# One block of row maxima computed in the last pair of heads instead of the pair in front of it

### What does this kernel compute?

```python
qkv = x @ W_qkv                                  # x: normed and modulated, 16 heads of 64
q, k, v = jnp.split(qkv, 3, axis=-1)
...
attn = jnp.einsum('bqhd,bkhd->bhqk', q, k) * scale
attn = jax.nn.softmax(attn, axis=-1)
out = jnp.einsum('bhqk,bkhd->bqhd', attn, v).reshape(Bq, Tq, INNER)
return out @ W_out + b_out
```

### Which lines change?

The last unit that pair 6 made for pair 7, ("max", 1, 4) in the second slot of d = 7, becomes the first of pair 7's own, in the first slot of d = 0; the three others of pair 7 each move one slot back, so that the eighth unit of chunk 1 stands behind the scores of d = 1 instead of in front of them. Both batches do this. The order of the units among themselves and their banks stay.

```diff
+LAST_TAKES = 1
...
 def units_at(p, d):
...
-    units = [(p, u) for u in OWN_UNITS] + ([(p + 1, u) for u in NEXT_UNITS] if p < PAIRS - 1 else [])
+    left = LAST_TAKES if p == PAIRS - 2 else 0
+    units = [(p, u) for u in (NEXT_UNITS[-LAST_TAKES:] if p == PAIRS - 1 else [])] + [(p, u) for u in OWN_UNITS]
+    if p < PAIRS - 1:
+        units += [(p + 1, u) for u in NEXT_UNITS[:len(NEXT_UNITS) - left]]
     return units[2 * d:2 * d + 1], units[2 * d + 1:2 * d + 2]
```

### What did one profiled run look like?

One profiled execution on the slowest core, in us unless ns is written; L12 is line 12 of the kernel. 1 busy time (PEld: TensorE's weight loads), 2 busy tenths in 40 slices (PEclk: granted clock), 3 DMA queues, 4 the chain that ended last, 5 costly groups with the idle time before them and its releaser, 6 DMA issues.

```text
span 1074.9 us, 17480 instructions
## 1 busy us (share of the span) xinstructions
PE 1047.8 (97%) x6572; PEld 681.1 (63%) x6572; DVE 730.4 (68%) x1167; ACT 730.4 (68%) x862; POOL 662.1 (62%) x365
## 2 busy tenths in 40 slices
PE   7999999999999998999999999999999999999997
PEld 6765655565655553888786555555555555458986
DVE  6765666666657687876886556665757667677677
ACT  3377787777777789383256777777777777856434
POOL 2089798978888997000004878988878797821000
PEclk9999999999999999999999999999999999999999
DMA  5101001111001101201003020000110100020101
GB/s 172 40 30 59 32 31 31 39 32 40 20 30 31 30 21 60 89 1 49 21 1 108 31 69 31 31 21 30 30 31 21 30 30 32 21 87 3 41 1 40
DMA packets 29951, 41.52 MB, mean 39 GB/s; under 512 B 4102, under 2 KB 22956, under 8 KB 29868
## 3 DMA queue, kind: packets, MB, share of 16 engines
q1 hardware_dynamic: 29836, 40.39, 11.7%
q10 hardware_dynamic: 32, 0.01, 0.0%
HBM read 38.16 MB, written 2.23 MB: 38 GB/s over the span
## 4 chain that ended last, share of the span: by engine, by line
PE 87%; DVE 6%; ACT 5%; issue 2%; DMA 0%; POOL 0%; ACTq 0%; DVEq 0%; POOLq 0%
PE ps L1489 20%; PE ps L1449 19%; PE ps L1468 15%; PE ps L1420 9%; PE ps L1502 8%; PE ps L1428 5%; PE ps L1626 4%; PE ps L1478 2%; ACT pb L1273 2%; PE ps L1667 2%; PE ps L1515 1%; DVE mpart L849 1%; PE ps L1399 1%; PE ps L1708 1%; ACT ps L1232 1%
## 5 line engine op out<-in xcount | busy, mean ns | idle before, releaser
L698 POOL TENSOR_TENSOR acc<-acc,pb 128x1024 f32<-128x1024 f32 x176 | 421.2, 2393 | 59.1 <-ACT pb L1273 42.9
L849 DVE TENSOR_REDUCE mpart<-ps 128x1 f32<-128x512 f32 x512 | 328.4, 684 | 179.9 <-PE ps L1449 178.7
L1273 ACT ACTIVATE pb<-ps 128x1024 f32<-128x1024 f32 x256 | 261.8, 1023 | 128.7 <-PE ps L1468 127.4
L1232 ACT COPY ps<-mb 128x1024 f32<-128x1024 f32 x256 | 260.2, 1017 | 24.0 <-DVE xs L791 1.3
L1489 PE MATMUL ps<-pb,vn 128*64 128x512 f32 x1024 | 247.5, 605 | 0.6 <-ACT o_raw L1245 0.6
L1449 PE MATMUL ps<-pt 64*128 64x512 f32 x1536 | 233.8, 409 | 4.6 <-DVE mpart L849 2.8
L1449 PEld LDWEIGHTS ps<-pt 64*128 64x128 f32 x1536 | 134.9, 184 | 121.5 <-issue 91.4
L1468 PE MATMUL ps<-pt 64*128 64x512 f32 x1536 | 201.3, 392 | 5.8 <-ACT ps L1232 5.8
L1468 PEld LDWEIGHTS ps<-pt 64*128 64x128 f32 x1536 | 144.6, 184 | 48.8 <-ACT ps L1232 16.4
L548 POOL TENSOR_TENSOR rstd<-veps,nhalf 128x4 f32<-128x4 f32 x16 | 17.2, 1075 | 201.8 <-DVE veps L773 201.8
L1489 PEld LDWEIGHTS ps<-pb,vn 128*64 128x64 f32 x1024 | 62.4, 136 | 114.8 <-issue 75.7
(11 more groups left out here) (175 smaller groups left out, 1545.0 us busy)
## 6 DMA issues: line engine op xcount, KB each, us to landing
mb<-negative_rows SPq DMA_DIRECT2D x32, 512.0 KB, 3.8
wraw<-in_L_cond_W_qkv_dram SPq DMA_DIRECT2D x32, 128.0 KB, 2.4
wvraw<-in_L_cond_W_qkv_dram SPq DMA_DIRECT2D x16, 128.0 KB, 3.7
negative_rows<-negT SPq DMA_DIRECT2D x128, 1.0 KB
Wof<-in_L_cond_W_out_dram SPq DMA_DIRECT2D x2, 1024.0 KB, 5.9
W1s<-in_L_cond_W_dram SPq DMA_DIRECT2D x2, 1024.0 KB, 5.0
W2s<-in_L_cond_W_dram SPq DMA_DIRECT2D x2, 1024.0 KB, 7.6
xs<-in_x_dram SPq DMA_DIRECT2D x4, 256.0 KB, 4.9
```

What stands on the lines that cost most here:

```text
L698: g_.tensor_tensor(acc[:, c, :, :], other, pb[:, s % 4, :, :], ALU.add).then_inc(presum_done, 1)
L849: v.tensor_reduce(mpart[:, h * TPC + t, kc:kc + 1], ring[bank], AX.X, ALU.max).then_inc(ring_free[bank], 1)
L1232: a.copy(st[S % 2], mb[:, S // TT % NC, :, :]).then_inc(fill_done, 1)
L1273: a.activation(pb[:, s % 4, :, :], st[s % 2], ACT.Exp, scale=DH ** -0.5).then_inc(exp_done, 1)
```

### What were the times without the change?

| | |
|---|---|
| time, median of 3 runs | 1077.92 us (1077.68 to 1077.98) |
| profiled execution: its time, its span | 1076.61 us, 1074.9 us |
| TensorE busy | 1047.8 us, 97% |
| VectorE busy | 730.4 us, 68% |
| ScalarE busy | 730.4 us, 68% |
| GpSimd busy | 662.1 us, 62% |
| chain that ended last | PE 87%, DVE 6%, ACT 5%, issue 2% |
| granted TensorE clock | 1.0 |

### What happened to the run time?

New time over old: 1.0024, so close to no change.

The changed kernel takes 1080.28 us (median of 20 runs, 1078.54 to 1082.70); beside it the kernel before takes 1077.76 us (20 runs, 1076.81 to 1079.17). The ratio is 1.0024, 95% interval 1.0018 to 1.0030: about 2.5 us slower, where 0.8 us faster was forecast. The mean granted TensorE clock was 0.997 in five of the 20 runs, the profiled one among them, and these five are the slowest (1081.58 to 1082.70 us); the other 15 have a median of 1079.89 us.

A forecast was written before the change was run, and what follows sets the result against it. TensorE was taken to set the pace through pair 6, ScalarE from the last pair's third double step; 0.7 us earlier less 0.3 us wait leaves 0.4 per batch, 0.8 in two: 1077.1 us, range 1076.0 to 1078.1.

The forecast's parts named there:

- Two batches give 0.8 us: Whole kernel: 0.4 us of gain left per batch after the wait for the maxima, 0.8 us in two batches, giving 1077.1 us.
- the term for the maxima: Last pair, chunk 1: the maxima's load lands near 934.6, the fill would be ready at 934.2 and waits some 0.3 us.
- 2.3 us from the slot: Last pair: the eighth unit ends about 2.3 us later against the rest of the pair, so the maxima's load is issued later.
- The exponential should start about 0.7 us earlier: Last pair: the exponential idle for 1.31 us until its score came starts about 0.7 us earlier, and ScalarE's train with it.
- The second score of the last pair: Handover from pair 6: ScalarE has only 0.46 us idle before the pair's first exponential, so this score soon waits for its fill.
- The second unit's wait for VectorE: Handover: this 0.39 us wait goes, since the moved unit's reductions no longer delay the normalisation in front of it.
- The strongest way to the other side: Store and load of the maxima take a microsecond longer, the fill comes 0.6 us later in each batch: 1079.1 us.

### Why was the prediction wrong?

**The main cause.** The change makes the eighth and last maximum unit of the last pair one slot later, and with it the load of the maxima of query chunk 1. The fill that starts chunk 1 then waits for this load: 1.85 us in batch 0 and 0.70 us in batch 1, where no fill waited for it before. With that wait alone taken away (the fills read maxima that were loaded early; all units stay where the change put them) the kernel takes 1077.07 us instead of 1080.28; the same edit leaves the kernel before at 1078.08 us, against 1077.92 beside it. With the late slot alone, and no unit taken from pair 6, the waits are 2.08 and 1.07 us and the kernel takes 1082.53 us. With the load of the next batch's x moved out of the way they shrink to 0.48 and 0.54 us and the time is 1079.19 us. Time follows the wait in all of these. One run was slow without it: with the units packed more tightly, so that the eighth stood in its old slot, no fill waited, but the third exponential of the last pair came 1.6 and 1.8 us later than before and the kernel took 1081.46 us. The packing cost that, and the change itself does not pack.

**"Two batches give 0.8 us": what failed was the term for the maxima.** The forecast had this wait in it, with 0.3 us per batch, behind a gain of 0.7 us; it measured 1.85 and 0.70, and the fill came 1.6 and 0.7 us later than before (from pair 6's last scores) instead of 0.4 us sooner. Three sizes were off:

- *The load was put at 3.8 us, the median of 32 loads.* In batch 0 the two loads of the next batch's x are issued 0.45 us behind it, and it took 4.8 us; it took 5.0 us there before the change as well, which left 0.6 us until its fill, against 1.8 us in batch 1, the batch that the forecast was read from. With x issued ahead of it, it took 3.4 us. In batch 1 it took 3.7 us, as forecast.
- *The issue of the load was put 1.5 us later than before* (2.3 us from the slot, less what was to be won ahead of it). Measured from pair 6's last scores it came 2.4 us later in batch 0 and 2.6 in batch 1. Measured from the pair's third exponential it is 2.5 us in both, so the 2.3 us was nearly right; the time to be won did not come. These sizes add up to the late fills: 2.4 us, less 0.2 us by which the load was shorter, less 0.6 us to spare, is 1.6 us in batch 0; 2.6, less 0.1, less 1.8, is 0.7 us in batch 1.
- *The loss was taken to end with the wait.* In batch 0 of the profiled run the fill came 1.6 us later than before, but the output projection that follows the pair began 4.6 us later (both measured from pair 6's last scores). The other 3.0 us are TensorE at its lower clock: one score, one group of products and one group of row sums took 1.65 + 3.68 + 1.65 = 6.98 us instead of 0.96 + 1.94 + 1.03 = 3.93. It was busy for only 3.5 of the 6 us from 413 to 419 us, towards the end of which the clock fell. Of 20 runs the five with the lowest mean clock (0.997) took 1081.58 to 1082.70 us, the 15 others 1079.89 in the median. So the 15 runs lost 2.1 us, about the 2.3 us by which the two fills were late, and the five lost some 2.4 us more. That the other four of these lost their clock at the same place is likely and not shown: one of the five has a trace.

**"The exponential should start about 0.7 us earlier": wrong, by VectorE.** This is the third exponential of the last pair, which sat idle for 1.31 us before the change. It started 0.17 us earlier in batch 0 and 0.05 us later in batch 1. The second score of the last pair waited 0.37 us for its fill, as was foreseen. The second unit's wait for VectorE, which was to vanish, was 0.20 and 0.50 us, against 0.28 and 0.39 before: the normalisation in front of its reductions, now begun earlier, took 2.61 and 2.93 us instead of 0.69 and 0.78, while GpSimd's additions ran one behind the other (15.3 us for six). In batch 0 it began at 394.72, inside an addition that ran from 394.40 to 396.78, and ended 0.55 us behind that addition; before the change it began at 396.06, between two additions (396.04 to 396.18). The Trainium skill, page "SBUF — State Buffer", section "Who interferes with whom", says that a VectorE instruction with two inputs in SBUF contends with a GpSimd instruction that reads SBUF, and that the order of issue decides which of the two waits; the trace agrees, since both inputs of the normalisation are in SBUF and the reductions, whose input is in PSUM, stayed at 0.6 to 0.7 us. The sum had no term for where the instruction falls against the additions. With the normalisation moved behind two units (and the wait for the maxima taken away) that exponential came 0.64 and 0.74 us earlier than before the change, the 0.7 us of the forecast; but the normalisation, again 2.58 us long in batch 0, then delayed the eighth unit, the train was 1.0 us behind two exponentials later, and the kernel took 1078.98 us against 1077.07 without this move.

**"The strongest way to the other side".** The prediction named a store and load one microsecond longer in each batch and gave it 1079.1 us; 0.05 was its chance for anything slower by over 0.2%, which came out (0.24%). Batch 0 went that way, with a load of 4.8 us; batch 1 did not, with 3.7 us, and was late because nothing was won at the handover. In batch 0 the longer load was there before the change as well: 5.0 us, with the x load 0.44 us behind it.

**What was right.** The forecast knew that the fill would wait for the late maxima, and the unit does come out of a stretch that TensorE bounds into one that has idle time. With the waits taken out of both kernels, the changed one is at 1077.07 us and the other at 1078.08. The runs of the two overlap (1076.68 to 1078.16, and 1077.05 to 1078.54), so a gain of 1 us is suggested and not settled. Their traces show less of it: from pair 6's last scores, the fill that starts chunk 1 comes 0.14 and 0.07 us earlier in the changed one. That 1077.07 lies near the forecast of 1077.1 is therefore no proof of the gain that was forecast.

### What carries over to other kernels?

When a producer is moved by one slot, follow the whole chain to its consumer (here reduction, negation, store, load, fill) and compare its end with the consumer's start in every instance, taking each transfer's own time and not the median: a chain with 0.6 us to spare in one batch and 1.8 in the other does not bear 2.4 us in either. Work moved into idle time is free only if its result has no deadline behind it. And a stage in which TensorE already idles in each double step is the place where one more pause can cost its clock, that is, more than the pause.

### What did the runs show of the hardware that was not expected?

- One pause of 1.43 us and one of 1.10 us in TensorE, with one score of 0.96 us between them, were followed by the lower clock from about 417 to 424 us. With the late slot alone, pauses of 1.66 and 1.10 us were followed by it in batch 0, and of 0.64 and 1.09 us in batch 1. Pauses of 0.28 and 1.09 us (batch 1 of the changed kernel) were not, nor were the idle times of 0.83 us in front of scores before the change.
- A negation of 128x8 elements in VectorE took from 0.17 to 2.29 us in one run. In the changed kernel it took 1.51 us, ending at 406.99 where an addition of GpSimd that began at 404.60 and takes about 2.39 us ends. With the late slot alone it took 2.20 us and ended at 407.26, again where an addition ends that began at 404.85 and takes about 2.39 us; with the eighth unit packed into its old slot, where no addition was running, it took 0.17 us. So this step between the eighth unit and the store lasted until the addition in hand had ended. An exponential or a fill in ScalarE showed no such spread (1.01 to 1.03 us).
- The last 512 KB load of the maxima of a batch landed after 4.4 to 5.0 us where SyncE issued two loads of 512 KB 0.45 us behind it, and after 3.4 to 3.8 us where it did not.
